# State-stationary scan with attention between its steps, transferred key and value blocks, plain rows in the tail

## The diff under test

The layout of the scan turns round: the state (128 features x 32 images) is the stationary operand and A's columns move, four column groups of 32 at a time, so a step's sum lies with images on partitions; VectorE turns it in 32x32 blocks, and ScalarE takes one tanh for the whole step. The products of the recurrence, the queries, keys, values and both output projections are single float32 products instead of three passes of high and low parts, and the splits go. Key blocks: TensorE repeats the keys, ScalarE and VectorE mask them by parity in four instructions, and four transfers place them in a tensor of zeros; values: eight transfers. The order of attention pieces between the steps is new. The positions and the token bias are added by VectorE rather than by a product; the first norm's moments go tile by tile. Three constant products are run at the start. The skip term `Dp * xn` becomes a product with a diagonal matrix in the sum. The tail leaves out the norm before the rotation: it quantises the plain rows, with a smallest step that stands in for the norm's, and folds the norm's variance into the last epsilon; for tiles 2 and 3 the rows are added by a product with the identity.

```diff
+            def keep_clock(n):
+                for i in range(n):
+                    nc.tensor.matmul(bank[3][:, :], warm[:, 0:P], warm, start=True, stop=True)
...
             def scan_step(t):
-                dst = [scan_bank(m, t % 2)[:, t // 2 * B:(t // 2 + 1) * B] for m in range(C)]
-                for k, state in ((0, state_m0), (1, state_m1)):
-                    pe.wait_ge(state, t)
-                    for m in range(C):
-                        ins = nc.tensor.matmul(dst[m], AT[:, k, m * P:(m + 1) * P], hid[:, k, (t - 1) * B:t * B],
-                                               start=False, stop=(k == 1), skip_group_check=True)
-                        if k == 1:
-                            ins.then_inc((step_m0, step_m1)[m], 1)
+                pe.wait_ge(state, t)
+                for k in range(C):
+                    for g in range(4):
+                        ins = nc.tensor.matmul(scan_cols(t)[32 * g:32 * g + 32], hid[:, k, (t - 1) * B:t * B],
+                                               scan_weights(AT, k, g), start=False, stop=(k == C - 1), skip_group_check=True)
+                ins.then_inc(stepped, 1)
+                if T // 2 - 1 <= t < T - 1:
+                    inputs_of(t + 1)
...
+            def turn(t):
+                dve.wait_ge(stepped, t + 1)
+                if t > 1:
+                    dve.wait_ge(state, t - 1)
+                nc.vector.transpose(turned_rows[:, t % 2].rearrange("p u b -> p (u b)"), scan_cols(t)).then_inc(turned, 1)
...
             def tanh_step(t):
-                for m, (step, state) in enumerate(((step_m0, state_m0), (step_m1, state_m1))):
...
+                act.wait_ge(turned, t + 1)
+                nc.scalar.activation(hid[:, :, t * B:(t + 1) * B], turned_rows[:, t % 2], ACT.Tanh).then_inc(state, 1)
...
-            for e in range(HPC):
-                nc.vector.tensor_scalar(kblk[:, :, e], krep.rearrange("p (b s) -> p b s", b=B), mask_k[:, e:e + 1], None,
-                                        ALU.mult).then_inc(kblk_ready, 1)
...
+            for odd in range(2):
+                nc.vector.tensor_scalar(k_rows[:, odd, R // 2:], repeated_keys(1), mask_odd[:, odd:odd + 1], None,
+                                        ALU.mult).then_inc(k_rows_dve, 1)
...
+        def place_keys(queue, g, done):
+            rows = slice(2 * g * HD, 2 * (g + 1) * HD)
+            queue.dma_start(blocks[rows, 2 * g:2 * g + 2], k_rows[rows]).then_inc(done, 16)
...
+            for g in range(3):
+                place_keys(sp, g, k_placed)
+            sp.wait_ge(vsd_ready, 1)
+            for e in range(HPC):
+                rows = slice(e * T, (e + 1) * T)
+                sp.dma_start(v_blocks[rows, e], v_sd[rows].rearrange("p n d -> p (n d)")).then_inc(v_placed, 16)
...
             def scores(n):
-                pe.wait_ge(q0_ready, 1)
-                pe.wait_ge(q1_ready, 1)
-                pe.wait_ge(kblk_ready, HPC)
+                pe.wait_ge(q_ready, 4)
+                pe.wait_ge(k_placed, 48)
+                pe.wait_ge(k_placed_pool, 16)
...
+            def mix_skip(t):
+                pe.wait_ge(skip_ready, C)
+                for c in range(C):
+                    tokens = xn[:, c].rearrange("q (b s) -> q s b", b=B)
+                    for k in range(TPT):
+                        nc.tensor.matmul(mix_dst(t)[B * k:B * k + B, c * P:(c + 1) * P], tokens[:, TPT * t + k], skip_diag[:, c],
+                                         start=(t == 2 and c == 0), stop=False, skip_group_check=True)
...
+            mix_states(0)
+            mix_skip(0)
+            scan_step(6)
+            mix_skip(3)
+            scores(0)
+            ternary_transposes()
+            scan_step(7)
+            scores(1)
+            scan_step(8)
+            mix_states(1)
+            scan_step(9)
+            mix_skip(1)
             probs_to_keys(0)
-            scan_step(8)
...
+            scan_step(10)
             probs_to_keys(1)
+            scan_step(11)
             attend(0)
...
-            def scale_rows(t, n_inverse):
-                after(n_inverse)
-                return step(nc.vector.tensor_scalar(quant[:, t], down_bank[t][:, 0:D], qinv[:, t:t + 1], QMAX,
-                                                    ALU.mult, ALU.min))
...
+                nc.vector.tensor_scalar(quant[:, t], rotated(t), qinv[:, t:t + 1], ROUND,
+                                        ALU.mult, ALU.add).then_inc(quant_ready, 1)
...
+            def add_rows(t):
+                pe.wait_ge(rows_scaled, t - 1)
+                nc.tensor.matmul(result_dst(t), ident, f_rows[:, t], start=True, stop=False)
```

More of the change, by code:

```diff
@@ L370, in unit_transposes, with patch_product @@
                 ins.then_inc(unit_T, 1)
-            def patch_product(k, p):
+            def patch_product(k, p, tiles=(0, 1)):
                 c, part = k // 2, k % 2
                 pe.wait_ge(unit_lo, 3 * c + part + 2)
-                for t in (2 * p, 2 * p + 1):
+                for t in [2 * p + i for i in tiles]:
                     ins = product(bank[t][:, 0:D], [(xT_hi[:, k, tile_cols(t)], xT_lo[:, k, tile_cols(t)])],
@@ new lines, in half_features, with queries @@
+            def half_features(k, p):
+                return xn[:, k].rearrange("q (b s) -> q b s", b=B)[:, :, p * T // 2:(p + 1) * T // 2]
+            def queries(m, p, chunks=range(C)):
+                if p == 1:
+                    pe.wait_ge(q_ready, m + 1)
+                for k in chunks:
+                    ins = nc.tensor.matmul(bank[6 + m][:, pair_cols(p)], wq_in[:, k, m * P:(m + 1) * P], half_features(k, p),
+                                           start=(k == 0), stop=(k == C - 1), skip_group_check=True)
+                if chunks[-1] == C - 1:
+                    ins.then_inc(q_done, 1)
@@ new lines, in keys_and_values, with repeat_keys @@
+            def keys_and_values():
+                for k in range(C):
+                    for g in range(NT):
+                        ins = nc.tensor.matmul(bank[3][32 * g:32 * g + 32, P:2 * P], wkv_in[:, k], xn[:, k, tile_cols(g)],
+                                               start=(k == 0), stop=(k == C - 1), skip_group_check=True)
+                ins.then_inc(kv_done, 1)
+            def repeat_keys():
+                pe.wait_ge(kv_ready, 1)
+                for g in range(NT):
+                    nc.tensor.matmul(repeated_keys(g // 2)[:, tile_cols(g % 2)], repeat[:, g], kv_cols[:],
+                                     start=True, stop=True).then_inc(k_done, 1)
+                tr(bank[3][:, 0:P], kv_cols[:]).then_inc(v_done, 1)
@@ new lines, in spread_values @@
+            def spread_values():
+                pe.wait_ge(vm_ready, 1)
+                nc.tensor.matmul(bank[3][:, :], spread, v_masked.rearrange("p e t d -> p (e t d)"),
+                                 start=True, stop=True).then_inc(vsd_done, 1)
+            pe.wait_ge(xn_c0, 1)
+            pe.wait_ge(xn_c1, 1)
+            pe.wait_ge(ld_wb, 16)
+            pe.wait_ge(h_ready, 2)
+            inputs_of(0).then_inc(stepped, 1)
+            inputs_of(1)
+            pe.wait_ge(ld_wq, 16)
@@ L501, in _ @@
+            queries(0, 0)
+            queries(1, 0)
+            pe.wait_ge(a_ready, 1)
+            scan_step(1)
+            for t in (2, 4, 6):
+                inputs_of(t)
+            norm1_transposes(1)
             scan_step(2)
-            queries(0, 1, q0_done)
+            for t in (3, 5, 7):
+                inputs_of(t)
             scan_step(3)
-            pe.wait_ge(vT_ready, 1)
-            for t in range(NT):
-                ins = tr(bank[5][:, t * HD:(t + 1) * HD], vT[:, t * P:(t + 1) * P], ident[0:HD, 0:HD])
@@ L508, in _ @@
-            ins.then_inc(vm_T, 1)
-            queries(1, 1, q1_done)
+            pe.wait_ge(xn_c0, 2)
+            pe.wait_ge(xn_c1, 2)
+            pe.wait_ge(ld_wkv, 32)
+            pe.wait_ge(h_ready, 4)
+            keys_and_values()
+            queries(0, 1, range(0, 1))
+            pe.wait_ge(repeat_ready, 1)
+            repeat_keys()
+            queries(0, 1, range(1, C))
             scan_step(4)
-            pe.wait_ge(krep_ready, 2)
-            pe.wait_ge(vm_ready, 1)
-            nc.tensor.matmul(bank[4][:, :], spread, v_masked.rearrange("p e t d -> p (e t d)"),
-                             start=True, stop=True).then_inc(vsd_done, 1)
+            queries(1, 1)
@@ L516, in _ @@
+            mix_skip(2)
             scan_step(5)
-            scores(0)
-            scan_step(6)
-            scores(1)
-            scan_step(7)
-            scan_inputs(1, 0, rhs_hi_part + rhs_lo_part, False, True)
+            spread_values()
             def probs_to_keys(n):
@@ L563, in mix_heads @@
             def mix_heads(t, last=True):
-                pe.wait_ge(wco_split, 2)
-                pe.wait_ge(o_lo, 2)
-                ins = product(mix_dst(t), [(oT_hi[:, k, tile_cols(t)], oT_lo[:, k, tile_cols(t)]) for k in range(C)],
```

(151 more changed lines are left out.)

834 lines of the change are left out of this document (361 added, 473 removed).

## The computation

```python
h = patches(x) @ W.T + b + pos_emb                  # (32, 16, 256)
xn = layernorm(h, ln1_w, ln1_b)
att = softmax((xn @ Wq) . (xn @ Wk) / 4)            # 16 heads, one key head, 16 keys
attn_out = (att @ (xn @ Wv)) @ Wo
for t in range(16):                                 # a recurrence over the tokens
    s = tanh(s @ A.T + xn[:, t] @ Wb)               # s: (32, 256)
    ys[t] = s @ Wc + Dp * xn[:, t]
mask = top 4 of 16 tokens of each image by h @ Wg + bg
x2 = h + (attn_out + ys) * mask + h * skip_gate * (1 - mask)
h2 = layernorm(h + x2 + gelu(layernorm(x2) @ W1 + b1) @ W2 + b2)
q = quantise_4_bits(h2 @ hadamard)                  # a scale of its own for each row
out = layernorm(h2 + q @ ternary(ffn_w).T)
```

## Baseline

| what | value |
|---|---|
| median of 3 runs | 123.1 us (121.95 to 123.88) |
| span of the profiled execution | 120.8 us |
| TensorE matmuls busy | 98.3 us (81%) |
| VectorE busy | 84.5 us (70%) |
| ScalarE busy | 61.1 us (51%) |
| GpSimd busy | 60.2 us (50%) |
| chain that ended last | TensorE 62%, VectorE 23%, transfers 4% |
| mean granted TensorE clock | 0.864 of full speed |

### One profiled run, no edit

The page is one execution under the profiler, slowest core; times in us unless marked ns, Lnnn a source line. Parts: engine busy times, 40 slices in busy tenths (PEclk is TensorE's granted clock), DMA queues, the critical chain, the costliest instruction groups (busy, mean ns, idle before and its releaser), DMA issues.

```text
span 120.8 us, 2157 instructions
## 1 busy us (share of the span) xinstructions
PE 98.3 (81%) x776; PEld 91.7 (76%) x776; DVE 84.5 (70%) x196; ACT 61.1 (51%) x146; POOL 60.2 (50%) x79
## 2 busy tenths in 40 slices
PE   0369999999967474999999979999999999985300
PEld 0269999999756255889988969999899999964200
DVE  0049854877999999989914797476996396796840
ACT  4056654254998420236716551599936487235110
POOL 6012673819999992069934300402984056074220
PEclk9999999999996555555558999999999999999955
DMA  2999966898000000000000000000000000001101
GB/s 53 315 365 343 229 116 92 279 315 294 25 3 0 0 0 5 0 3 0 5 0 0 0 0 5 3 0 0 0 5 0 0 0 5 3 0 47 40 21 65
DMA packets 8795, 7.97 MB, mean 66 GB/s; under 512 B 3384, under 2 KB 8008, under 8 KB 8785
## 3 DMA queue, kind: packets, MB, share of 16 engines
q1 hardware_dynamic: 8688, 7.79, 22.7%
q0 software_dynamic: 96, 0.05, 0.1%
HBM read 7.31 MB, written 0.52 MB: 65 GB/s over the span
## 4 chain that ended last, share of the span: by engine, by line
PE 62%; DVE 23%; DMA 4%; issue 3%; POOL 1%; ACT 1%; SPq 1%; POOLq 0%; DVEq 0%
PE bank L344 38%; PE bank L336 10%; DVE early L1049 9%; PE bank L472 9%; DMA early<-in_x_dram 4%; PE bank L485 3%; DVE hb_space L1040 3%; PE bank L536 2%; DVE q_space L1166 1%; DVE o_lo_space L962 1%; DVE xn_lo_space L962 1%; ACT o_hi_space L865 1%; DVE x L1154 1%; DVE amax L1216 1%; POOL rstd L1341 1%
## 5 line engine op out<-in xcount | busy, mean ns | idle before, releaser
L472 PEld LDWEIGHTS bank<-hid,AT 128*128 128x128 f32 x120 | 18.8, 236 | 3.2 <-issue 2.0
L472 PE MATMUL bank<-hid,AT 128*128 128x32 f32 x120 | 19.0, 308 | 0.9 <-ACT hid L785 0.9
L785 ACT ACTIVATE hid<-bank 128x32 f32<-128x32 f32 x32 | 5.8, 199 | 19.8 <-PE bank L472 17.1
L344 PE MATMUL bank<-early_r 128*128 128x256 f32 x88 | 13.5, 302 | 0.5 <-ACT early_r L913 0.5
L344 PEld LDWEIGHTS bank<-early_r 128*128 128x128 f32 x88 | 11.9, 202 | 1.1 <-ACT early_r L913 0.7
L1049 DVE TENSOR_SCALAR early<-xn_space,cst 128x512 f32<-128x512 f32 x8 | 11.0, 1432 | 0.0
L1346 POOL TENSOR_TENSOR rstd<-var,neg_half 128x1 f32<-128x1 f32 x7 | 3.9, 551 | 13.7 <-DVE var L1203 13.7
L1341 POOL TENSOR_TENSOR rstd<-var,neg_half 128x2 f32<-128x2 f32 (+1 forms) x5 | 3.5, 704 | 14.3 <-DVE var L1160 8.7
L892 ACT ACTIVATE ff_space<-bank,b1c 128x256 f32<-128x256 f32 x16 | 8.1, 503 | 4.9 <-PE bank L344 4.9
L344 PE MATMUL bank<-xn_hi_space,proj_r 128*128 128x128 f32 (+2 forms) x52 | 9.8, 335 | 0.0
L344 PEld LDWEIGHTS bank<-xn_hi_space,proj_r 128*128 128x128 f32 x52 | 8.5, 234 | 0.1
(11 more groups left out here) (169 smaller groups left out, 280.6 us busy)
## 6 DMA issues: line engine op xcount, KB each, us to landing
ff_space<-in_L_attn_W_dram SPq DMA_DIRECT2D x2, 1024.0 KB, 10.6
early<-in_x_dram SPq DMA_DIRECT2D x3, 512.0 KB, 5.6
early<-in_L_tok_W_dram SPq DMA_DIRECT2D x3, 256.0 KB, 4.9
out_dram<-q_space SPq DMA_DIRECT2D x4, 128.0 KB
cst<-in_consts_dram SPq DMA_DIRECT2D x1, 456.0 KB, 4.4
fw_in<-in_L_ffn_weight_dram SPq DMA_DIRECT2D x1, 256.0 KB, 6.7
a_in<-in_L_attn_A_dram SPq DMA_DIRECT2D x1, 256.0 KB, 6.8
proj_in<-in_L_attn_Wb_dram SPq DMA_DIRECT2D x1, 256.0 KB, 7.4
```

The costliest lines, as they stand in the source:

```text
L344: ins = nc.tensor.matmul(dst, lhs[i][a], rhs[i][b], start=first and n == 0, stop=last and n == len(passes) - 1, skip_group_check=check)
L472: ins = nc.tensor.matmul(dst[m], AT[:, k, m * P:(m + 1) * P], hid[:, k, (t - 1) * B:t * B], start=False, stop=(k == 1), skip_group_check=True)
L785: nc.scalar.activation(hid[:, m, t * B:(t + 1) * B], scan_bank(m, t % 2)[:, t // 2 * B:(t // 2 + 1) * B], ACT.Tanh).then_inc(state, 1)
```

## Timing with the edit

New time over old: 0.7985, so faster.

| | before | after |
|---|---|---|
| median, us | 123.49 (121.95 to 125.64, 4 runs) | 97.63 (97.38 to 98.72, 4 runs) |
| span of the profiled execution, us | 120.8 | 95.8 (97.61 us unprofiled) |
| mean granted TensorE clock | 0.864 | 0.979 |
| VectorE busy, us | 84.5 | 65.7 |
| GpSimd busy, us | 60.2 | 49.2 |

The ratio is 0.7985 (95% interval 0.7865 to 0.8106): a fifth faster. The forecast was 101 us in a range of 93 to 110. Executions of a kernel fall into a faster and a slower state, and every ratio here compares fast ones alone.

What follows compares the result with a forecast made beforehand. From about 29 to 79 us it took VectorE, then a slow TensorE, to bound the kernel. 123.1 - 15 (scan and attention) - 2.5 (tail) - 1.5 (front) - 3 (second pair's waiting) = about 101 us, between 93 and 110.

Steps and rivals of the forecast that it cites:

- VectorE's key products hold the scores for 10.9 us, and taking them off brings the scores 9 us forward: Scan and attention: without VectorE writing key blocks for 10.9 us, scores start near 38 us, not 46.9, about 9 us earlier.
- four masks and four transfers: Scan: these replace VectorE's writing of the key blocks and should make them in some 4 us.
- TensorE, idle while VectorE writes the keys, is granted half its clock: Old scan: TensorE's clock falls to 0.54, then 0.50; a step costs 1.85 us against 0.81 at full speed.
- TensorE stays at half clock for a good part of the new scan, so 35 us and not 28: New scan and attention: waits in hops and for transfers bring half clock; 35 us instead of 50, 15 us saved.
- The sum at full clock, 28 us: New scan and attention: 17 us for 16 steps plus about 11 us of attention pieces and single products exceeding the hops.
- A new step costs about 1.05 us with its hops, 17 us for 16, the pieces of attention more than fill the hops: Scan step: matmuls 0.4 us, turn 0.25, tanh 0.2, hand-overs 0.2; attention pieces and single products exceed hops by about 11 us.
- The feed-forward part keeps its work, but gains 3 us by less waiting of the second pair: Feed-forward, 79 to 106.7 us: TensorE-bound work stays; attention's earlier end lets the second tile pair wait less, about 3 us.
- The front loses 1.5 us: Front, before the scan: the position product and a split go, about 1.5 us saved.
- The tail loses 2.5 us: Tail behind the feed-forward part: two or three fewer VectorE instructions per tile, about 2.5 us off the chain.

## Looking back

### Why the prediction was right, and where its steps were wrong

The forecast was 101 us, 22 us less, and the kernel takes 97.6 us, with a ratio of 0.7985 (0.7865 to 0.8106). By spans (120.8 to 95.8 us) 25.0 us went, and 20.1 of them in the scan with its attention, which shrank from 50.4 to 30.3 us.

The main cause: in the kernel before, VectorE was held by GpSimd's instructions, above all by the splitting of weights into high and low parts, and TensorE partly stood waiting behind it and ran at half clock (1.2 GHz) from 37 to 64 us. With GpSimd's splits of Wc, Wo, W1 and W2 left out of the old kernel and four idle products keeping TensorE's clock up, everything else in place, it took 111.2 us (ratio 0.894, 0.883 to 0.906), its clock was 1.00 through the scan, and the scan took 38.2 us. So 12.2 of the 20.1 us are the price of these holds and of the lost clock together.

How the 12.2 us divide between the holds and the clock is not shown. Eleven idle products alone gave about 3 us (121.1 us), but the clock fell all the same, to 0.50 from 69 to 81 us, after TensorE had stood 2.1 us waiting for VectorE; the splits left out without idle products were not run. Nor is it shown which part of the change ends the holds. The changed kernel has no splits of Wc and Wo and no skip products on GpSimd, but it still splits W1, in eight pieces (5.8 us from 37.5 us), and W2; its VectorE has half the work in the scan (22.0 instead of 41.4 us), and the longest of its instructions there takes 1.39 us. Cutting the split of W1 into eight pieces in the old kernel, with seven idle products, gave 118.9 us, not clear of the 121.1 us.

The other 7.9 us of the scan (38.2 to 30.3 us) lie in what else the change did: TensorE busy 36.6 us (4 of them the idle products) to 29.1 us, VectorE 34.6 to 22.0 us. How they divide between the state-stationary step, the single products and the new order was not isolated.

Point by point:

- *VectorE's key products hold the scores for 10.9 us, and taking them off brings the scores 9 us forward.* The size was near and the reason wrong. The first scores came at 36.0 us instead of 46.9, but 4.4 us of that are the earlier start of the scan; counted from there it is 6.5 us. And the eight products are 0.4 us of work each (three in 1.19 us with the splits left out); they took 1.4 on average, one of them 4.73 us, because GpSimd ran beside them. With six of the eight left out the old kernel still took 120.1 us: a comparison of 32x256 took over the wait, 4.71 us where it needs 0.41. The step read the duration of an instruction as its work. The four masks and four transfers in their place took about 6.5 us from the first mask to the scores, not 4, but TensorE had other work, 5.7 of the 6 us from 30 to 36 us.
- *TensorE, idle while VectorE writes the keys, is granted half its clock.* Not so at the start: the clock fell between 36.5 and 37.0 us, and TensorE's first wait for VectorE ran from 38.4 to 41.0 us. Before the fall it had stood 0.9 us, up to 34.5 us, waiting for ScalarE's tanh, and had then worked on. With idle products put in from about 32 us on, the clock stayed at 1.00 up to 48 us in all five runs that had them. Lines of the kernel before, TensorE's instructions with their waits, then stretches:

```profile
34.46 1.08 PE L472 MATMUL bank<-hid,AT 128*128 128x32 f32 x8 [0.89 <-ACT hid L785]
...
41.00 2.04 PE L514 MATMUL bank<-hb_space,cst 128*128 128x512 f32 x2 [2.60 <-DVE hb_space L1054]
```

```profile
36.00:38.00 2.00, 2.00 (x14) 2.00 (x14) 2.00 (x4) 1.73 (x4) 1.90 (x3) 0.72 0.02 4
38.00:40.00 2.00, 0.41 (x2) 0.27 (x2) 2.00 (x2) 1.75 (x5) 2.00 (x3) 0.50 0.00 0
```

- *TensorE stays at half clock for a good part of the new scan, so 35 us and not 28.* Wrong: the granted clock was 1.00 in every stretch up to 82 us, and the scan took 30.3 us. The sum at full clock, 28 us, was the better one. A long hold by VectorE can still cost it: with 11 us of VectorE work put ahead of the keys TensorE ran dry, the changed kernel's clock fell to 0.50 until about 50 us and the time rose to 111.0 us.
- *A new step costs about 1.05 us with its hops, 17 us for 16, the pieces of attention more than fill the hops.* The mechanism holds: 0.36 to 0.43 us on TensorE, 0.24 us for the turn, 0.26 us for the tanh, and TensorE idle for 1.2 of the 30.3 us (its busy time of 29.1 includes modelled ends). 9.8 us of idle products put into its queue, beside 3.4 us of VectorE work, cost 8.6 us.
- *The feed-forward part keeps its work, but gains 3 us by less waiting of the second pair.* It gained nothing: 27.7 us before, 27.9 after, TensorE busy in all but 0.2 us of either. There was no waiting to win back, as the busy time of the old stretch already said.
- *The front loses 1.5 us.* Mis-sized: the first step came 4.4 us earlier (28.6 to 24.2 us). Which of the earlier loads, the missing position product or the norm tile by tile gave it was not run.
- *The tail loses 2.5 us.* Mis-sized: 0.7 us. Fewer VectorE instructions per tile do not shorten it by their sum. From the third tile's row maximum to the fourth's it went from 4.18 to 3.62 us; behind that the way is as long as before, 5.54 and 5.42 us to the start of the last VectorE instruction, through quantising, two TensorE stages, statistics and GpSimd's root.

The errors partly cancel: 5 us too little in the scan and 3 in the front against 3 too much in the feed-forward part and 2 in the tail. That the sum came within 4 us is in part luck.

### What to carry to other kernels

Compare an instruction's duration with that of its like elsewhere in the trace before pricing its removal: one that takes 4.7 us here and 0.4 there is a wait, and taking it out hands the wait to the next in line. Look at what GpSimd does in the same microseconds, and see whether its long instructions can go before rebuilding what they seem to slow; cutting one of them into short pieces gained little here. Stretches in which a busy engine has no idle time, such as the feed-forward part here, have nothing to give back to an earlier start.

### What the runs showed of the hardware

In the kernel before and in its variants, VectorE instructions that read only SBUF waited for GpSimd's whole instruction. The masked product of 128x512 took 0.47 us with GpSimd idle, about 0.95 us beside GpSimd's products and splits of 256 to 512 columns, and 4.73 us beside a split of 2048 columns (4.68 us); a copy of 32x4 went from 0.16 to 1.2 us beside a split of 512 columns (1.27 us). The Trainium skill, "SBUF — State Buffer", section "Who interferes with whom", says that VectorE and GpSimd share a pair of ports that is taken for a whole instruction, so that whichever comes second blocks until the first is done. The Trainium skill names there as open to this VectorE's copies and products with a scalar, where their operands meet certain conditions, and its operations on two SBUF inputs, against a GpSimd instruction that reads SBUF. These traces agree, with the 4.71 us comparison beside the 4.53 us split.

Once the clock had fallen, work without a gap did not always bring it back. In the old kernel with six of the eight key products left out TensorE had no gap in the records from 39 to 63 us, and the granted clock stayed at 0.50 (1.2 GHz) until about 64 us; in the changed kernel with 11 us of VectorE work put ahead of the keys it was back at 1.00 (2.4 GHz) by 51 us, after TensorE had taken up work near 44 us. Stretches of the first of the two:

```profile
39.00:42.00 3.00, 3.00 (x29) 2.47 (x31) 2.93 (x3) 1.50 (x6) 3.00 (x3) 0.50 0.00 0
...
60.00:63.00 3.00, 3.00 (x38) 2.46 (x39) 0.79 (x2) 1.42 (x4) 1.53 (x2) 0.50 0.00 0
63.00:66.00 3.00, 3.00 (x21) 3.00 (x21) 1.23 (x3) 0.95 (x4) 0.00 (x0) 0.70 0.00 0
```

What tells the two apart was not tested.
